# A residual kernel with an MLP and a long convolution: table functions moved to GpSimd, the last rows copied inside SBUF

## The edit

ScalarE's exponential and two sines over the tables (128 partitions by 320 elements) are replaced by polynomials on GpSimd; the tanh stays. `spread` multiplies a 3 by 3 square of each 4 by 4 square and copies the rest. ScalarE takes all the high halves (`SHARE_PAIR = PAIRS`). The kernel products, the store of `K` and the Toeplitz loads stand at later pairs, and the loads of Toeplitz slots 2 and 3 come after stage 1. For channels 0 and 1, the rows of pairs 56 to 59 are now copied from tile to tile inside SBUF, as those of pairs 60 to 63 already were, where they had been read back from the scratch in DRAM.

```diff
+LOWEST = -87.0
+TWICE_SIN_HALF = (... 5 factors ...)
+COS_HALF = (... 6 factors ...)
...
-        K_PAIR = 40
-        SPLIT_PAIR = 46
-        TOEP_PAIR = 54
-        SHARE_PAIR = 40
+        K_PAIR = 49
+        SPLIT_PAIR = 54
+        TOEP_PAIR = 58
+        SHARE_PAIR = PAIRS
...
-            return 5 if h == 0 else 6 if h < EARLY else 2 if h < PARTED else 1
-        PARTED = 5
+            return NX if h == 0 else NX + 1 if h < EARLY else 2 if h < PARTED else 1
+        PARTED = 4
...
                     sp.wait_ge(x1_ready, 2 * p + 2)
-                    if PAIRS - 4 <= p < PAIRS - 2:
+                    if PAIRS - NX + 2 <= p < PAIRS - 2:
                         for h in range(EARLY):
                             copy_rows(h, p)
                     store_x1(p)
+                    if p == PAIRS - NX + 1:
+                        for h in range(EARLY):
+                            sp.wait_ge(*stored(PAIRS - XS + h))
+                            for n in (p - 1, p):
+                                copy_rows(h, n)
...
-                    if TOEP_PAIR <= p < TOEP_PAIR + NT:
+                    if TOEP_PAIR <= p < TOEP_PAIR + 2:
...
-                    if p == PAIRS - 3:
-                        for n in range(PAIRS - NX, PAIRS - 4):
-                            sp.wait_ge(*stored(n))
-                        for h in range(EARLY):
-                            load_rows(sp, h, 2 * (PAIRS - NX), 2 * (PAIRS - 4))
...
+            for n in range(EARLY):
+                sp.wait_ge(c_loaded[n], 16 * parts_of(n))
             for h in range(PARTED, NX):
                 load_channel(h, h)
+                if h - PARTED < NT - 2:
+                    load_toeplitz(h - PARTED + 2, h - PARTED + 2)
...
+            def polynomial(o, a, factors):
+                link(line(o, a, factors[0], factors[1]))
+                for c in factors[2:]:
+                    link(mul(o, o, a))
+                    link(shifted(o, o, c, 1.0))
+
+            link(mul(tab_k[:], tab_im[:], tab_im[:]))
+            polynomial(tab_c[:], tab_k[:], TWICE_SIN_HALF)
+            link(mul(tab_c[:], tab_c[:], tab_im[:]))
+            polynomial(turns, tab_k[:], COS_HALF)
+            link(mul(tab_im[:], tab_c[:], turns))
+            link(nc.gpsimd.tensor_scalar(tab_re[:], tab_re[:], LOWEST, 0.0, ALU.max, ALU.min))
+            link(line(tab_k[:], tab_re[:], 1.0 / math.log(2.0), MAGIC))
+            link(shifted(tab_k[:], tab_k[:], -MAGIC, 1.0))
+            for part in LN2_PARTS:
+                link(scaled(turns, tab_k[:], -part))
+                link(add(tab_re[:], tab_re[:], turns))
+            polynomial(turns, tab_re[:], [1.0 / math.factorial(n) for n in range(7, -1, -1)])
+            link(shifted(tab_re[:].bitcast(I32), tab_k[:], 127.0, float(1 << 23)))
+            link(mul(tab_re[:], turns, tab_re[:]))
...
-            pool.wait_ge(s_trig, 4)
...
             def spread(dst_c, dst_s, base):
-                shape = [P, H // 4, 4, 4]
+                shape = [P, H // 2, 3, 3]
...
+                    scaled(square(dst, every)[:, :, 3, :], a[:, base].rearrange("p k h -> p h k"), 1.0)
+                    scaled(square(dst, every)[:, :, 0:3, 3], a[:, base + 1, 0:3].rearrange("p k h -> p h k"), 1.0)
...
             nc.scalar.activation(sm("t_step"), sm("re"), ACT.Tanh, scale=0.5).then_inc(s_trig, 1)
-            act.wait_ge(s_tables, 1)
-            nc.scalar.activation(tab_re[:], tab_re[:], ACT.Exp).then_inc(s_trig, 1)
-            nc.scalar.activation(tab_c[:], tab_im[:], ACT.Sin, scale=0.5).then_inc(s_trig, 1)
-            act.wait_ge(s_trig, 3)
-            nc.scalar.activation(tab_im[:], tab_im[:], ACT.Sin).then_inc(s_trig, 1)
             stage1(TRIG_PAIR, PAIRS)
             copy_last_rows()
```

More of the change, by code:

```diff
@@ L22 @@
 PI_BELOW = 3.1415925
+LOWEST = -87.0
+TWICE_SIN_HALF = (1.0176144365843791e-08, -3.095157979216937e-06, 0.0005208156304236139, -0.04166664486098041,
+                  0.999999995696675)
+COS_HALF = (-2.543995175047166e-10, 9.671914653951473e-08, -2.1700562699592253e-05, 0.0026041647592272,
+            -0.12499999838779512, 0.9999999997790227)
 def build_cond_residual(
@@ L198, in build_cond_residual @@
         s_parT = sem("s_parT")
-        s_tables = sem("s_tables")
         s_abs2 = sem("s_abs2")
@@ L359, in stage1 @@
                         store_zeros()
+                    if p == K_PAIR:
+                        store_turned()
                     if p == K_PAIR + 2:
-                        store_turned()
-                    if p == K_PAIR + 4:
                         load_turned()
                     sp.wait_ge(x1_ready, 2 * p + 2)
-                    if PAIRS - 4 <= p < PAIRS - 2:
+                    if PAIRS - NX + 2 <= p < PAIRS - 2:
                         for h in range(EARLY):
@@ L374, in stage1 @@
                         load_w(p + NW - 1, at[(p - 1) % NX])
-                    if p == SPLIT_PAIR:
+                    if p == SPLIT_PAIR + 1:
                         store_kernel()
-                    if TOEP_PAIR <= p < TOEP_PAIR + NT:
+                    if TOEP_PAIR <= p < TOEP_PAIR + 2:
                         if p == TOEP_PAIR:
@@ L556, in _ @@
             link(add(tab_im[:], tab_im[:], tab_k[:]))
-            nc.gpsimd.tensor_scalar(tab_im[:], tab_im[:], PI_BELOW, -PI_BELOW, ALU.min, ALU.max).then_inc(s_tables, 1)
+            link(nc.gpsimd.tensor_scalar(tab_im[:], tab_im[:], PI_BELOW, -PI_BELOW, ALU.min, ALU.max))
+            def polynomial(o, a, factors):
[3 more added lines that the diff above has]
+                    link(shifted(o, o, c, 1.0))
+            turns = outer[:].rearrange("p h x -> p (h x)")[:, 0:5 * H].rearrange("p (k h) -> p k h", h=H)
+            link(mul(tab_k[:], tab_im[:], tab_im[:]))
[12 more added lines that the diff above has]
+            link(mul(tab_re[:], turns, tab_re[:]))
             scaled(ident2[:], ident[:, 0:N], 1.0)
@@ L561, in _ @@
             link(add(ident2[:], ident2[:], ident[:, N:P]))
-            pool.wait_ge(s_trig, 4)
             scaled(sm("sin"), tab_im[:, 0, :], 1.0)
             link(mul(tab_c[:], tab_c[:], tab_c[:]))
-            link(scaled(sm("sin2"), tab_c[:, 0, :], 1.0))
+            link(scaled(sm("sin2"), tab_c[:, 0, :], 0.25))
             mul(tab_im[:], tab_im[:], tab_re[:])
-            link(line(tab_c[:], tab_c[:], -2.0, 1.0))
+            link(line(tab_c[:], tab_c[:], -0.5, 1.0))
             link(mul(tab_c[:], tab_c[:], tab_re[:]))
@@ L585, in spread @@
             def spread(dst_c, dst_s, base):
-                shape = [P, H // 4, 4, 4]
[L588 to L591, removed]
+                shape = [P, H // 2, 3, 3]
+                halves = [slice(q * (H // 2), (q + 1) * (H // 2)) for q in range(2)]
+                by_low = lambda t, hs: t[:, base, 0:3, hs].rearrange("p k h -> p h k").unsqueeze(2).to_broadcast(shape)
+                by_high = lambda t, hs: t[:, base + 1, 0:3, hs].rearrange("p k h -> p h k").unsqueeze(3).to_broadcast(shape)
+                square = lambda t, hs: t[:, hs].rearrange("p h (x y) -> p h x y", y=4)
+                inner = lambda t, hs: square(t, hs)[:, :, 0:3, 0:3]
+                every = slice(0, H)
                 for a, b, dst, join in ((pow_c, pow_s, dst_c, sub), (pow_s, pow_c, dst_s, add)):
-                    for hs in quarters:
-                        mul(split(dst, hs), by_low(a, hs), by_high(pow_c, hs))
-                        ins = mul(split(outer, hs), by_low(b, hs), by_high(pow_s, hs))
+                    for hs in halves:
+                        mul(inner(dst, hs), by_low(a, hs), by_high(pow_c, hs))
+                        ins = mul(inner(outer, hs), by_low(b, hs), by_high(pow_s, hs))
                     link(ins)
-                    for hs in quarters:
-                        ins = join(dst[:, hs], dst[:, hs], outer[:, hs])
+                    scaled(square(dst, every)[:, :, 3, :], a[:, base].rearrange("p k h -> p h k"), 1.0)
+                    scaled(square(dst, every)[:, :, 0:3, 3], a[:, base + 1, 0:3].rearrange("p k h -> p h k"), 1.0)
+                    for hs in halves:
+                        ins = join(inner(dst, hs), inner(dst, hs), inner(outer, hs))
                     link(ins)
```

## What the kernel has to compute

```python
h   = gelu(einsum('bct,bch->bht', x * cmask, W_sess[session_ids]) + b_sess[session_ids])   # exact gelu
x   = x + (einsum('bht,hs->bst', h, W2) + b2) * tmask

dt  = exp(log_dt); A = -exp(log_A_real) + 1j * A_imag; dtA = A * dt[:, None]
Ct  = C * (exp(dtA) - 1) / A
K   = 2 * real(einsum('hn,hnl->hl', Ct, exp(dtA[:, :, None] * arange(T))))
y   = causal_convolution(x, K) + x * D[:, None]
x   = x + y * (arange(T) < length)
```

## Baseline

| | |
|---|---|
| times of three runs | 594.71, 598.82, 599.23 us |
| the profiled execution: its own time, its span | 596.3 us, 594.5 us |
| busy share of the span: TensorE, VectorE, ScalarE, GpSimd | 97%, 75%, 68%, 73% |
| chain that ended last, by engine: TensorE, ScalarE, DMA | 87%, 5%, 3% |
| TensorE busy in 60 to 120 us, and in 300 to 580 us | 60.00 of 60, 280.00 of 280 us |
| ScalarE busy in 60 to 120 us | 57.85 of 60 us |
| DMA share and rate in 60 to 120 us | 0.97, 324 GB/s |
| granted clock in 45 to 60, 235 to 240, 240 to 245, 245 to 250 us | 0.77, 0.64, 0.50, 0.83 |
| first sum of `far_u` (the input of the kernel products) done; products begin | 143.44 us; 152.47 us |
| last `x1_ready` of stage 1; first product of stage 2 (`take_in`) | 234.63 us; 241.38 us |

### Profiler output for the unedited kernel

One profiled execution on the slowest core, in us unless ns is written; L12 is line 12 of the kernel. 1 busy time (PEld: TensorE's weight loads), 2 busy tenths in 40 slices (PEclk: granted clock), 3 DMA queues, 4 the chain that ended last, 5 costly groups with the idle time before them and its releaser, 6 DMA issues.

```text
span 594.5 us, 17025 instructions
## 1 busy us (share of the span) xinstructions
PE 574.5 (97%) x5760; PEld 405.8 (68%) x5760; DVE 443.0 (75%) x808; ACT 401.3 (68%) x703; POOL 436.5 (73%) x540
## 2 busy tenths in 40 slices
PE   6988999999999997999999999999999999999996
PEld 4222323233332322999999999999999999999995
DVE  6785888988899994567766776677667766776674
ACT  4998999999778874455665566556655655565554
POOL 3849999999947400478887888788878887887780
PEclk9997999999999999799999999999999999999999
DMA  6997999999999999757887787778778887787743
GB/s 190 350 293 248 310 327 330 326 330 313 324 263 307 314 276 313 225 157 208 231 221 221 208 227 223 216 205 231 222 214 207 232 224 212 206 233 218 221 100 143
DMA packets 63635, 145.93 MB, mean 245 GB/s; under 512 B 9436, under 2 KB 30695, under 8 KB 63591
## 3 DMA queue, kind: packets, MB, share of 16 engines
q1 hardware_dynamic: 62646, 143.69, 80.5%
q10 hardware_dynamic: 944, 1.68, 0.8%
HBM read 75.90 MB, written 67.27 MB: 241 GB/s over the span
## 4 chain that ended last, share of the span: by engine, by line
PE 87%; ACT 5%; DMA 3%; issue 2%; SPq 1%; DVE 1%; ACTq 0%; DVEq 0%
PE psum L1227 21%; PE psum L1122 16%; PE psum L1110 12%; PE psum L1204 11%; PE psum L1236 10%; PE psum L1166 9%; PE psum L1209 4%; PE psum L1186 3%; ACT hid L755 2%; DMA x_scratch<-xt 2%; ACT xs L741 2%; DMA ws_raw<-in_L_cond_W_sess_dram 1%; DMA xt<-in_x_dram 1%; PE psum L1177 0%; DMA xt<-x_scratch 0%
## 5 line engine op out<-in xcount | busy, mean ns | idle before, releaser
L1227 PE MATMUL psum<-toep,xs 128*128 128x256 f16 (+1 forms) x1536 | 158.9, 247 | 0.0
L755 ACT ACTIVATE hid<-psum,bias_all 128x1024 f32<-128x1024 f32 x128 | 135.8, 1111 | 26.9 <-PE psum L1112 21.9
L813 ACT ACTIVATE state<-psum 128x128 f16<-128x128 f32 x192 | 53.3, 278 | 143.6 <-PE psum L1204 127.9
L1227 PEld LDWEIGHTS psum<-toep,xs 128*128 128x128 f16 x1536 | 131.9, 98 | 10.5
L966 DVE SCALAR_TENSOR_TENSOR xs<-psum,xs 128x512 f16<-128x512 f32 x128 | 88.5, 691 | 51.1 <-ACT xs L802 51.1
L1122 PE MATMUL psum<-hid,w_sb 128*64 128x512 f32 x512 | 125.0, 609 | 1.0 <-ACT k_raw L746 0.5
L928 DVE SCALAR_TENSOR_TENSOR xs<-xt,channel_scale,xs 128x1024 f16<-128x1024 f32 x64 | 90.4, 1412 | 30.0 <-ACT xs L741 29.1
L510 POOL TENSOR_TENSOR gen<-far_u,near_c 128x512 f32 (+2 forms) x66 | 70.9, 1074 | 46.8 <-issue 41.8
L1110 PE MATMUL psum<-xs,w_tab 64*128 64x512 f16 x384 | 96.3, 385 | 6.5 <-ACT hid L755 6.5
L1204 PE MATMUL psum<-xs,in_tab 128*128 128x128 f16 x1152 | 96.3, 220 | 0.3 <-DVE state L987 0.3
L938 DVE SCALAR_TENSOR_TENSOR xt<-psum,b_col,xt 128x512 f32<-128x512 f32 x128 | 90.2, 740 | 8.3 <-PE psum L1122 7.7
(11 more groups left out here) (158 smaller groups left out, 766.1 us busy)
## 6 DMA issues: line engine op xcount, KB each, us to landing
xt<-in_x_dram SPq DMA_DIRECT2D x64, 512.0 KB, 5.8
x_scratch<-xt SPq DMA_DIRECT2D x128, 256.0 KB, 4.3
out_dram<-xt SPq DMA_DIRECT2D x63, 512.0 KB, 3.0
xt<-x_scratch SPq DMA_DIRECT2D x59, 512.0 KB, 5.0
toep<-k_halves SPq DMA_DIRECT2D x64, 128.0 KB, 5.7
w_second<-w_tab SPq DMA_DIRECT2D x64, 32.0 KB, 4.9
xt<-x_scratch ACTq DMA_DIRECT2D x3, 448.0 KB, 7.2
xt<-x_scratch SPq DMA_DIRECT2D x2, 448.0 KB, 5.9
```

The costliest lines, as they stand in the source:

```text
L755: nc.scalar.activation(hid[:, p % 2, j, :], flat(hid_banks(p, j)), ACT.Gelu, bias=bias_all[:, 2 * p + j:2 * p + j + 1], scale=UNSCALE).the ...
L1227: M(y[:, 0:CHUNK - b * P], u_halves[u][:, s % 2, PER * c + b, :], toep[:, s % NT, half, b * P:CHUNK], start=c % 2 == 0 and b == 0 and n == ...
```

## Measured

The edit saved 0.94% of the run time.

| | before | after |
|---|---|---|
| median of 20 runs (lowest to highest) | 598.45 us (593.16 to 599.4) | 592.11 us (588.19 to 597.75) |
| profiled execution: its own time, its span | 596.3, 594.5 us | 594.18, 592.1 us |
| busy: TensorE, VectorE, ScalarE, GpSimd | 97%, 75%, 68%, 73% | 97%, 74%, 69%, 77% |

The ratio of after to before is 0.9906, with a 95% interval of 0.9887 to 0.9925: about 5.6 us were gained, where 10.5 were forecast.

What follows compares the result with a forecast made beforehand. TensorE was taken to set the end nearly everywhere. The terms 7 (table loads) + 1.5 (wait between stages) + 2 (clock) gave about 10.5 us off 598.8: 588 us predicted, in 583 to 594 us.

Steps and rivals of the forecast that it cites:

- Table loads: ScalarE, pairs 7 to 10 of stage 1: without three table loads, functions and lowered clock, 7 us come back.
- A shorter wait between the stages: Change of stages: SBUF copies leave pair 62's as last, taking 1 to 2 us off TensorE's 2.87 us wait.
- Clock behind that wait: After the change of stages: a shorter gap returns 2 us of an estimated 5 us lost to lowered clock.
- No wait at the kernel products: Pair 49: GpSimd's input comes some 10 us later, near 153 us, before the products near 174 us; no wait.
- the smaller squares: GpSimd's work ahead of the kernel products: smaller squares save an estimated 16 us.
- High halves on ScalarE alone: Stage 1: ScalarE's high halves keep the 3.27 us that pairs before 40 already hold.
- The strongest counter-argument: Stage 1, near DMA's limit (share 0.97): loads and copies fall behind, returning the 10 us as waits, ending at 598 us.

Runs made afterwards that it cites:

- the second trace of the change: The changed kernel run again unchanged, as the control beside the other kernels: 591.78 us (median of 10), ratio 0.9909 to the kernel before; trace span 589.8 us.

## Looking back

### Why the prediction was right in its direction and too large

The main cause of the gain is what the forecast put first: ScalarE no longer stops in the middle of stage 1 for an exponential and two sines with their three table loads. With these put back alone, the kernel took 600.8 us in place of 591.78, and its ratio to the kernel before was 0.9996 (0.9949 to 1.0044) in place of 0.9909 (0.9872 to 0.9946), so nothing of the gain was left.

- **Table loads, 7 us forecast: right.** From the output of pair 6 to that of pair 10 TensorE took 20.49 us before and 13.14 after, 7.35 less, and 20.48 with the functions put back. In the kernel before, 5.40 us were the pause itself (gelu of pairs 7 and 8 began 8.67 us apart, not 3.27), and 2.02 us more went in the next two pairs, at a granted clock of 0.77. None of it came back later: at full pace TensorE is busy in 60.00 of 60 us and ScalarE in 57.85. The Trainium skill ("ScalarE: Activation LUTs", What ACT_TABLE_LOAD costs) gives about 1.28 us for the load and 1.38 us more for a drain. The traces agree with the load (1.28 us) and show no drain: each function starts 0.01 to 0.02 us behind its load.
- **A shorter wait between the stages, 1.5 us forecast: this step failed.** The forecast was that copies inside SBUF would leave pair 62's rows as the last and take 1 to 2 us off the wait of 2.87 us. The wait was 3.03 and 4.10 us in two traces of the change. In the first, pair 62's copies were the last, but they took 4.46 us to land after they were sent. In the second, pair 61's were: eight more copies stood in the sync queue, which issues in order beside the stores, and pair 61's went out 5.7 us after their sums. With the rows read back from DRAM again (both kernels with the products at pair 51) pair 61's copies went out at once and the wait was 1.87 us in place of 3.84; the time was 590.77 in place of 590.97 us, no difference. That the issue work is the reason is read from the timelines; no run isolated it, and why pair 62's copies took 4.46 us in one trace and 3.31 in another is open.
- **Clock behind that wait, 2 us forecast: mis-sized.** From the first turn of stage 2 to the start of the last products of channel 1 the two traces of the change took 15.5 and 16.7 us, before 17.0: 1.5 and 0.3 us came back. With the rows of channel 2 asked for later, one traced execution had a wait of 0.99 us and a clock of 1.00 and took 588.1 us; the other four had a mean clock of 0.990 or 0.991, and the median stayed at 591.74 us.
- **No wait at the kernel products: right on GpSimd, and it missed the stop.** GpSimd's polynomials took 41 us, not 33, since 12 of the 41 operations met VectorE's one low-half instruction of a pair and took 0.8 to 1.0 us longer (that the two engines hold each other up there is argued from this). GpSimd went on with the tables 33.9 us later than before, the smaller squares and what lies between gave back 13.3 us, and the products' input came 20.5 us later, not 10. With 10 us in hand this cost nothing. But TensorE stopped amid the 128 kernel products, after 110 of them: 3.96 us, with 6.8 us lost in all, in one trace, and 0.35 us lost in the next. With the products two pairs later there was no long stop, and one pair earlier it lay behind them (1.79 us). A 16 KB piece of instructions moved in or just ahead of each long stop; where no long stop came, one had moved 1 us or more ahead of the products. So I take the stop for TensorE waiting for its own program; that is argued, not shown. The Trainium skill ("Runtime: NRT & Kernel Launch", Instruction fetch mechanics) says that instructions come in 16 KiB blocks while the engine works, and that this is mostly hidden. The blocks agree (25 pieces and 0.41 MB in that queue); if the stop is this fetch, it was not hidden here. With the products two pairs later the median was only 0.8 us lower, within both intervals, so the stop is not shown to be what the median lacks; how many executions have it long is not known.
- **High halves on ScalarE alone: right.** Pairs keep 3.27 us to the end of stage 1.

So of 10.5 us, 7.35 came at the place named. In the second trace of the change 1.2 us went into the longer wait and 0.35 us into the products, and 0.3 us of clock came back: 7.35 - 1.2 - 0.35 + 0.3 = 6.1 us, beside 5.6 us by the ratio and 6.3 by the medians. (The spans of that trace and of the one before are 4.7 us apart, 589.8 and 594.5 us: the sum leaves out a slower start of 1.9 us in the second trace, told in the last section.) The strongest counter-argument (DMA too busy to give back the pause) was wrong in stage 1, where pairs held 3.27 us, and partly right at its end, where copies and stores stood in each other's way.

### What to carry to other kernels

Look for an engine that is nearly full in a repeated step, and price a one-time pause there by the spacing of the steps around it, clock included: that forecast held to 0.4 us. Replacing a slow transfer by many small ones on a queue that issues in order can move the wait to the queue's own issue time (here 4.2 to 5.7 us), so count the issues ahead of the last one that is needed. Where an engine stops amid a burst of short instructions and no semaphore holds it, move the burst by a few steps: that tells whether the stop belongs to the place. And a chain of operations moved to GpSimd should be priced with what VectorE runs beside it: 41 us here, where 33 were counted.

### What the runs showed that was not expected

- The first products of pair 0 take 0.60 us each in all eight traces, as long as such products took at the granted clock of 0.50 behind the long stop. Those of pair 1 take 0.38 us each in some executions and 0.60 us in others (0.38 in the first trace of the changed kernel, 0.60 in the second), and then the output of pair 1 starts at 22.0 to 22.6 us in place of 20.4 to 20.7. These 2 us are in five of the eight traces, and the granted clock is shown as 1.00 there. All five are of the changed kernel or its variants, and the kernel before was traced once, without them; whether the change has a part in them is not known. Single traces are not to be compared below 2 us without a look at this.
- After waits of 1.72 to 4.10 us between the stages the granted clock fell to 0.64 or less in one of the next windows of 5 us, in all seven traces; after the one of 0.99 us it stayed at 1.00.
